# A graph network kernel: the GEMM of the random-feature stage laid between its feature steps, and the edge counts in two matrices

**Trace summary.** The page is one execution under the profiler, slowest core; times in us unless marked ns, Lnnn a source line. Parts: engine busy times, 40 slices in busy tenths (PEclk is TensorE's granted clock), DMA queues, the critical chain, the costliest instruction groups (busy, mean ns, idle before and its releaser), DMA issues. The chain is left out here.

```text
span 2742.5 us, 34028 instructions
## 1 busy us (share of the span) xinstructions
PE 2232.4 (81%) x12813; PEld 2012.9 (73%) x12813; DVE 1081.8 (39%) x1427; ACT 536.6 (20%) x878; POOL 1277.0 (47%) x727
## 2 busy tenths in 40 slices
PE   5799989539496365799988988988599985699997
PEld 3799978339496354799966666666399985698897
DVE  5777757421225884411144344444611213111111
ACT  1322213210101011100033333333200002122221
POOL 2487878431272036566488888885122300121111
PEclk7899999769797576899999799999799985799999
DMA  7355565768710011332266676674331228487963
GB/s 270 157 119 114 105 165 115 57 153 156 149 32 16 6 40 39 126 77 58 67 213 213 218 221 217 218 224 144 125 148 52 95 101 333 150 281 260 325 212 54
DMA packets 256155, 399.44 MB, mean 146 GB/s; under 512 B 145063, under 2 KB 177598, under 8 KB 249026
## 3 DMA queue, kind: packets, MB, share of 16 engines
q1 hardware_dynamic: 76626, 251.84, 27.0%
q0 software_dynamic: 148176, 58.56, 14.2%
q10 hardware_dynamic: 31264, 87.87, 9.4%
HBM read 247.96 MB, written 162.13 MB: 150 GB/s over the span
## 5 line engine op out<-in xcount | busy, mean ns | idle before, releaser
L75 PE MATMUL ps<-rh,wh 128*128 128x418 f32 x1344 | 495.2, 368 | 141.2 <-DVE rl L1117 114.5
L76 PE MATMUL ps<-rl,wh 128*128 128x418 f32 x1344 | 480.9, 358 | 0.0
L77 PE MATMUL ps<-rh,wl 128*128 128x418 f32 x1344 | 480.2, 357 | 0.0
L218 POOL DMA_INDIRECT cnt_flat<-edge_counts x160 | 324.0, 2025 | 236.8 <-DMA cnt_flat<-edge_counts 174.6
L210 POOL DMA_INDIRECT w_flat<-edge_weights x160 | 334.7, 2092 | 188.4 <-DMA w_flat<-edge_weights 100.2
L75 PE MATMUL ps<-wh,rh 128*128 128x256 f32 x1280 | 364.1, 284 | 33.5 <-POOL rl L553 20.8
L75 PEld LDWEIGHTS ps<-rh,wh 128*128 128x128 f32 x1344 | 259.9, 193 | 155.9 <-issue 107.8
L76 PE MATMUL ps<-wl,rh 128*128 128x256 f32 x1280 | 362.9, 283 | 0.0
L77 PE MATMUL ps<-wh,rl 128*128 128x256 f32 x1280 | 362.7, 283 | 0.0
L75 PEld LDWEIGHTS ps<-wh,rh 128*128 128x128 f32 x1280 | 243.7, 190 | 34.7 <-issue 21.0
L76 PEld LDWEIGHTS ps<-rl,wh 128*128 128x128 f32 x1344 | 260.7, 194 | 9.1 <-issue 5.8
(11 more groups left out here) (304 smaller groups left out, 3600.6 us busy)
## 6 DMA issues: line engine op xcount, KB each, us to landing
raw<-moe SPq DMA_DIRECT2D x64, 512.0 KB, 5.3
moe_hi<-wh SPq DMA_DIRECT2D x64, 512.0 KB, 2.6
moe_lo<-wl SPq DMA_DIRECT2D x64, 512.0 KB, 4.1
expert_high<-moe_hi SPq DMA_DIRECT2D x16, 1376.0 KB, 16.0
expert_low<-moe_lo SPq DMA_DIRECT2D x16, 1376.0 KB, 20.1
w_flat<-wl POOLq DMA_DIRECT2D x4, 4096.0 KB, 39.1
w_flat<-w_flat POOLq DMA_DIRECT2D x3, 4096.0 KB, 33.6
expert_high<-moe_hi SPq DMA_DIRECT2D x8, 1536.0 KB, 24.9
```

Source lines behind the costliest of these rows:

```text
L75: pe.matmul(out, lh, rh, start=first, stop=False)
L76: pe.matmul(out, lh, rl, start=False, stop=False)
L77: return pe.matmul(out, ll, rh, start=False, stop=last)
L218: pool.indirect_dma_start(out=cnt_flat[:, :], out_offset=bass.IndirectOffsetOnAxis(ap=self.c_index[:, t:t + 1], axis=0), in_=self.count[:, ...
```

**Timings so far.**

| stretch, us | what runs | TensorE busy | GpSimd busy | VectorE busy | clock | DMA share |
|---|---|---|---|---|---|---|
| 860 to 1010 (150) | second layernorm, start of the int8 product | 65.0 | 32.9 | 125.5 | 0.60 | 0.09 |
| 1010 to 1337 (327) | end of it, third layernorm, node-major product | 271.4 | 205.6 | 101.1 | 0.88 | 0.26 |
| 1337 to 1946 (609) | random features | 533.7 | 459.7 | 265.6 | 0.91 | 0.62 |
| 1946 to 2180 (234) | graph stage | 206.7 | 59.9 | 64.6 | 0.92 | 0.34 |

**Computes.**

```python
xn = _layernorm(x)
x = x + _L1_gnn_ref(xn, edge_index, W, b) + _L1_mix_ref(xn[None], ...)[0]
x = x + _L1_ffn_ref(_layernorm(x)[None], ...)[0]

# _L1_gnn_ref: normalised neighbour sum
h = jnp.einsum('nd,od->no', x, W) + b
norm = deg_inv_sqrt[row] * deg_inv_sqrt[col]
out = jax.ops.segment_sum(norm[:, None] * h[col], row, num_segments=num_nodes)

# _L1_mix_ref: 16 heads of 64, 256 random features
def _kernel_features(x, random_matrix):
    return (jax.nn.elu(jnp.einsum('bhsd,dm->bhsm', x, random_matrix)) + 1.0) / 16
q_prime, k_prime = _kernel_features(q, random_matrix), _kernel_features(k, random_matrix)
kv = jnp.einsum('bhsm,bhsd->bhmd', k_prime, v)
out = jnp.einsum('bhsm,bhmd->bhsd', q_prime, kv)
normalizer = jnp.maximum(jnp.einsum('bhsm,bhm->bhs', q_prime, k_prime.sum(axis=2))[..., None], 1e-6)
out = (out / normalizer).transpose(0, 2, 1, 3).reshape(B, S, D) @ Wo + bo
```

**Patch.** The GEMM of a pair is cut into six chunks of one bank (two banks in turn) and eight steps each. The last two chunks of a pair are laid between its key-feature steps, and the first four of the next pair between its query-feature pieces; the first pair's first four run ahead. VectorE moves each chunk out by itself, and the division by the normaliser is spread over three pieces. Features use fewer banks. The loops over pairs are written out. GpSimd splits the two weight tiles of a pair at its start and before the fifth expert piece, and makes its count additions at the pair's end.

The counts go into two matrices in turn, so that an addition waits for the one before the last. The shares are now `sparse` 16, `ffn8` 32, `vh` 72 (11 after each of the first three items, then 3), `fa` 40. Both matrices are zeroed, and in the graph stage GpSimd issues a DMA per row that adds the second matrix's row to the first's in SBUF.

```diff
+C_CHAINS = 2
...
-        cnt_flat = dram("cnt_flat", [TT * P * NT + P, 1])
-        cnt_s = cnt_flat[0:TT * P * NT, :].rearrange("(j p f) o -> j p (f o)", p=P, f=NT)
+        cnt_flat = [dram(f"cnt_flat{n}", [TT * P * NT + P, 1]) for n in range(C_CHAINS)]
+        cnt_s = [c[0:TT * P * NT, :].rearrange("(j p f) o -> j p (f o)", p=P, f=NT) for c in cnt_flat]
...
             def add_counts(self, pool, groups):
 
                 for t in groups:
-                    if t:
-                        pool.wait_ge(c_added, 16 * t)
-                    pool.indirect_dma_start(out=cnt_flat[:, :], out_offset=bass.IndirectOffsetOnAxis(ap=self.c_index[:, t:t + 1], axis=0),
-                                            in_=self.count[:, t:t + 1], in_offset=None, compute_op=ALU.add).then_inc(c_added, 16)
+                    c = t % C_CHAINS
+                    if t >= C_CHAINS:
+                        pool.wait_ge(c_added[c], 16 * (t // C_CHAINS))
+                    pool.indirect_dma_start(out=cnt_flat[c][:, :], out_offset=bass.IndirectOffsetOnAxis(ap=self.c_index[:, t:t + 1], axis=0),
+                                            in_=self.count[:, t:t + 1], in_offset=None, compute_op=ALU.add).then_inc(c_added[c], 16)
 
...
-                    sp.dma_start(cnt_s[:, :, :].rearrange("j p f -> p j f"),
-                                 zero_row.rearrange("p (j f) -> p j f", j=1).broadcast_to([P, TT, NT])).then_inc(c_zeroed, 16)
+                    for counts in cnt_s:
+                        sp.dma_start(counts.rearrange("j p f -> p j f"),
+                                     zero_row.rearrange("p (j f) -> p j f", j=1).broadcast_to([P, TT, NT])).then_inc(c_zeroed, 16)
...
             def scalar(self, act, load_x=None):
                 for k in range(3):
-                    act.dma_start(tmp[:, k, :], cnt_s[k]).then_inc(self.got[k], 16)
+                    act.dma_start(tmp[:, k, :], cnt_s[0][k]).then_inc(self.got[k], 16)
                 for k in range(TT):
                     act.wait_ge(self.scaled, k + 1)
                     act.copy(high_of(k), tmp[:, k % 3, :]).then_inc(self.high, 1)
                     if 1 <= k <= TT - 3:
                         act.wait_ge(self.low, k)
-                        act.dma_start(tmp[:, (k + 2) % 3, :], cnt_s[k + 2]).then_inc(self.got[(k + 2) % 3], 16)
+                        act.dma_start(tmp[:, (k + 2) % 3, :], cnt_s[0][k + 2]).then_inc(self.got[(k + 2) % 3], 16)
+
+            def gpsimd(self, pool):
+                for k in range(TT):
+                    pool.wait_ge(self.got[k % 3], 16 * (k // 3 + 1))
+                    pool.dma_start(tmp[:, k % 3, :], cnt_s[1][k], accum_op=ALU.add).then_inc(self.whole[k % 3], 16)
 
             def tensor(self, pe):
...
-                        dve.wait_ge(self.got[k % 3], 16 * (k // 3 + 1))
+                        dve.wait_ge(self.whole[k % 3], 16 * (k // 3 + 1))
...
+                        beside(pool, m + 1)
...
+            Q_TURN = 5
 
             def turn_of(n):
-                return n // PARTS * TURNS + n % PARTS
+                u = n % PARTS
+                return n // PARTS * TURNS + (1 + u if u < Q_TURN - 1 else 2 + u)
...
+            CHUNKS = 6
+            K_STEPS = (7, 2, 1, 1, 1, 1, 1, 1, 1, 0)
+            Q_STEPS = (6, 6, 5, 5, 5, 5)
+
+            def chunk_bank(g):
+
+                return ps[:, 6 + g % 2, 0:CH]
 
...
-                b = (6, 1, 3)[j % 3]
+                b = (1, 3)[j % 2]
...
-                return ((6, 7), (0, 5))[x // 2 % 2][x % 2]
+                return (5, 0)[x % 2]
...
+                    def halve_item(p, q):
+                        at, size = TURNS * p + (Q_TURN if q else 0), ITEM if p < KT - 1 else 5 * P
+                        pool.wait_ge(chunk_done, CHUNKS * p + 3 * q + 3)
+                        halve(at, wh[:, q, 0:size], wl[:, q, 0:size])
+
...
                     pool.sem_inc(split, 2)
                     for p in range(KT):
-                        for n in range(PARTS * p, PARTS * p + PARTS):
-                            at, size = turn_of(n), MOE_PIECES[n][2]
-                            pool.wait_ge(raw_in[at % 2], 16 * (at // 2 + 1))
+                        halve_item(p, 0)
+                        for u in range(PARTS):
+                            n = PARTS * p + u
+                            if u == Q_TURN - 1:
+                                halve_item(p, 1)
                             if n >= 2:
                                 pool.wait_ge(m_out[n % 2], 32 * (n // 2))
-                            halve(at, m_high[n % 2][:, 0:size], m_low[n % 2][:, 0:size])
-                            beside(pool, (PARTS + 2) * p + n % PARTS)
-                        for q in range(2):
-                            at, size = TURNS * p + PARTS + q, ITEM if p < KT - 1 else 5 * P
-                            pool.wait_ge(raw_in[at % 2], 16 * (at // 2 + 1))
-                            pool.wait_ge(used, 2 * p + q + 1 + 2)
-                            halve(at, wh[:, q, 0:size], wl[:, q, 0:size])
-                            beside(pool, (PARTS + 2) * p + PARTS + q)
-                    pool.wait_ge(c_added, 16 * ET)
+                            size = MOE_PIECES[n][2]
+                            halve(turn_of(n), m_high[n % 2][:, 0:size], m_low[n % 2][:, 0:size])
+                        beside(pool, p)
+                    for c in range(C_CHAINS):
+                        pool.wait_ge(c_added[c], 16 * (ET // C_CHAINS))
...
+                    def gemm_step(g, k):
+
+                        p, t = g // CHUNKS, g % CHUNKS
+                        c, slot = t % 3, t // 3
+                        if k == 0:
+                            if c == 0:
+                                pe.wait_ge(split, 2 + TURNS * (p - 1) + (Q_TURN if slot else 0) + 1 if p else slot + 1)
+                            if g >= 2:
+                                pe.wait_ge(chunk_out, g - 1)
+                        f, tokens = slice(P * k, P * k + P), slice(CH * c, CH * c + CH)
+                        last = mm3(pe, chunk_bank(g), wh[:, slot, f], wl[:, slot, f], rh[:, k, tokens], rl[:, k, tokens],
+                                   k == 0, k == KT - 1)
+                        if k == KT - 1:
+                            last.then_inc(chunk_done, 1)
+
...
+                    for g in range(4):
+                        for k in range(KT):
+                            gemm_step(g, k)
+                    for p in range(KT):
+                        beside_k = [(CHUNKS * p + t, k) for t in (4, 5) for k in range(KT)]
+                        beside_q = [(CHUNKS * (p + 1) + t, k) for t in range(4) for k in range(KT)] if p < KT - 1 else []
+                        pe.wait_ge(chunk_out, CHUNKS * p + 3)
+                        for j in range(TT):
+                            w = TOKS[j]
+                            if j >= 2:
+                                pe.wait_ge(kfeat, p * TT + j - 1)
+                            elif p:
+                                pe.wait_ge(att, p * 3 - 1 + j)
+                            for h in range(2):
+                                r = slice(HD * h, HD * h + HD)
+                                last = pe.matmul(k_bank(w, j)[:, h, :], k_t[r, P * j:P * j + w], rm[r, :], start=True, stop=True)
+                            last.then_inc(kproj, 1)
+                            for _ in range(K_STEPS[j]):
+                                gemm_step(*beside_k.pop(0))
+                            if j >= 1:
+                                kv_product(p, j - 1)
+                        kv_product(p, TT - 1)
+                        for y in range(PIECES // 2):
+                            c, mh = y // 2, y % 2
+                            pe.wait_ge(chunk_out, CHUNKS * p + 3 + c + 1)
+                            if y == 0:
+                                pe.wait_ge(tables, p + 1)
+                            for h in range(2):
+                                r = slice(HD * h, HD * h + HD)
+                                pe.matmul(ps[:, q_bank(2 * y + h), 0:CH], rm[r, P * mh:P * mh + P],
+                                          q_t[r, CH * c:CH * c + CH], start=True, stop=True).then_inc(qproj, 1)
+                            for _ in range(Q_STEPS[y] if beside_q else 0):
+                                gemm_step(*beside_q.pop(0))
+                            out_product(p, 2 * y)
+                            out_product(p, 2 * y + 1)
 
...
+                    def evict(g):
+                        p, t = g // CHUNKS, g % CHUNKS
+                        dst, b = (k_t, 2) if t < 3 else (q_t, 3)
+                        c = t % 3
+                        dve.wait_ge(chunk_done, g + 1)
+                        dve.tensor_scalar(dst[:, CH * c:CH * c + CH], chunk_bank(g), bcol[:, b, p:p + 1], None, ALU.add)\
+                           .then_inc(chunk_out, 1)
+
...
+                    for g in range(4):
+                        evict(g)
+                    for p in range(KT):
```

(157 more changed lines are left out.)

89 lines of the change are left out of this document (17 added, 72 removed).

**After the run.** New time over old: 1.0182, so slower.

The changed kernel took 2785.4 us, the median of four (2779.2 to 2791.5), against 2730.4 us before: a ratio of 1.0182 (95% interval 1.0136 to 1.0228). It is slower by about 55 us. The forecast was 2700 us with a range up to 2742 us.

The account below looks back on a forecast made before the run. It took the random-feature stage as the bound, TensorE and GpSimd both nearly full. 2728.7 - 75 + 30 + 18 + 3 = 2705 us, stated as 2700 because TensorE may do better; range 2655 to 2742 us.

Parts of the forecast that it names:

- Gain of the feature stage: Random-feature stage: the GEMM laid between feature steps hides TensorE's waits, about 61 us a pair; stage 609 to 534 us, 75 saved.
- The loads of expert tiles: Random-feature stage, GpSimd: tile loads no longer hidden behind additions, so 5 us allowed a split; in the contrary case 6 us.
- The prediction's sum for GpSimd: Random-feature stage: 88 splits at 5 us and 40 additions left, about 515 us, close to TensorE's time.
- Additions ahead of the row splits: Node-major stage: 33 instead of 9 additions in the first three items start the row splits about 30 us late: +30 us.
- Accumulating transfers: Graph stage, ten count rows: about 7 us per turn of three buffers, a little over three turns, partly hidden: +18 us.
- Second zeroing: Zeroing a second matrix, together with the additions between the int8 products, costs +3 us.
- The way to the other side: Feature stage gains only 40 us, GpSimd waiting for expert weights; late splits and transfers cost 60: 2749 us, no separate chance.

**Why the prediction was wrong.**

**The cause.** The kernel became slower because serving the edge counts from two matrices, with their additions moved, costs about 89 us, while the new random-feature stage gains about 33. The costs are 37.5 us in the node-major stage, where more additions run ahead of work that TensorE waits for, 36.7 us in the graph stage, where each row gets an accumulating transfer, about 12 us for zeroing the second matrix, and 2.5 us in the int8 stage, which is no more than single traces of it differ by. The gain is 22 us measured with the new feature stage alone (one matrix, the additions where they were: 2706.6 us against 2728.8 us), and some 10 us more from the additions moved out of that stage. The parts close: from 2706.6 us, adding 36.8 (gained back when the moved additions of the node-major stage were laid later), 36.7 (gained back in the graph stage without the transfers), 10.7 (zeroing twice) and 2.5, less 10.4, gives 2782.9 us; the changed kernel took 2785.4 us. Some of these terms are medians and some stages of single traces, so the sum is good to some 10 us.

**Gain of the feature stage: forecast 75 us, measured 31 to 44.** The prediction said that a head pair takes 73.6 us, that some 14 us of it is waiting or work at the lower clock, and that the GEMM laid between the feature steps hides this, down to 61 us. The direction was right: TensorE now has the GEMM to do where it waited for VectorE and ScalarE. The size failed, and this is the largest miss of the sum. First, 73.6 us is a mean over six pairs, one of which took 83.7 us at a clock of 0.78; the others take about 71.7 us, and a second trace of the same kernel has only such pairs and 586.0 us for the stage instead of 599.1. Second, the waits to be hidden were fewer. In a pair of 71.6 us TensorE was busy 63.3 us and idle 8.3; in a new pair of 64.8 us it is busy 62.0 and idle 2.8. So 61 us a pair was less than TensorE's busy time alone, and a pair gains 6.9 us. Third, not every part of the stage gains. The first pair now carries four of the six GEMM chunks of the second, and its row is stored 98.7 us after the stage's start, against 81.7 and 79.6 before. The last pair has no GEMM behind it: its six query pieces start 6 to 7 us apart (1913.3, 1919.5, 1925.4, 1932.7, 1939.8, 1947.1 us), TensorE waits for the features of each, and from the first piece to the end of the stage it takes 49.9 us against 36.3 before. Against the trace without a slow pair the stage gains 31.3 us, against the other 44.4.

The loads of expert tiles, which I had feared as a second limit, set nothing: GpSimd waits 66.9 us in all for them, but also 5.4 to 6.4 us for TensorE in each full pair. The prediction's sum for GpSimd was also off: 88 splits at 5 us and 84 us of additions make 524 us, not 515. Nothing hangs on it, as with all 88 additions back in the stage it took 565.1 us, and its last attention row came 553.1 us after its start against 550.7.

**Additions ahead of the row splits: forecast 30 us, measured 37.5.** The prediction said that 33 instead of 9 additions, at 2.28 us each, run before GpSimd can make the low halves of the activation rows (the row splits), for which TensorE's first product waits. That was right, and shown: one addition takes 2.3 us, and the product waited 47.8 us for the row splits instead of 10.4. With the same 72 additions in the stage, but only 9 of them ahead of the row splits, the stage was back at 304.3 us (303.9 before).

**Accumulating transfers: forecast 18 us, measured 36.7.** The prediction took about 7 us a transfer, paid once per turn of three buffers, over "a little more than three turns, partly hidden". The transfer was sized well (a median of 7.7 us measured). The step that failed is the number of turns and the hiding. ScalarE reloads a buffer with row k + 2 only after it has waited for row k, so the ten rows come in five groups of 3, 2, 2, 2 and 1, which follow one another 13 to 17 us apart, and the last row is scaled 72.3 us into the stage instead of 37.9. Nothing of it was hidden: with the transfers left out the graph stage was back at 169.5 us. On the price of one transfer, the Trainium skill (DMA: Bandwidth & Descriptors, "Anatomy of one DMA — SWDGE (gpsimd) path") gives for a DMA issued from GpSimd a fit of 2.0 us plus the bytes over 436 GB/s. For 627 KB that makes an estimate of 3.5 us; the accumulating transfer, issued from GpSimd, landed in 7.7 us, about double. The plain load of the same size, issued from ScalarE, landed in 3.9 us, and in 5.1 in the trace of the kernel before.

**Second zeroing: forecast within a term of 3 us, measured about 12.** The prediction gave 3 us to the zeroing and the additions between the int8 products together, without a reason, and that step failed too. The first weight tile was issued on the same queue behind two writes of 6270 KB instead of one, and ScalarE waited 23.4 us for it instead of 4.5. From the issue of the zeroing to the int8 product are on average 12.4 us more, though single traces vary (492.5 to 501.4 us with one zeroing, 499.6 to 519.0 with two). With the zeroing issued twice in the kernel that had the new feature stage alone, the time rose by 10.7 us. The Trainium skill (DMA: Bandwidth & Descriptors, "Queues, rings and completion order") says that on each DMA engine descriptors are consumed in ring order; the later landing of a tile behind the zeroing, in all five traces that have two zeroing writes, agrees with that. No run moved the tile to another queue, so a mere sharing of the DMA engines isn't ruled out.

**The way to the other side.** The prediction named 2749 us as the strongest case, with a feature gain of 40 us because GpSimd waits for loads and stores, and 60 us for the splits and transfers. The gain came out near that, but not for that reason, as GpSimd did not set the pace. The cost was 74 us for the two, and the zeroing was missing from it.

**What stays open.** Zeroing twice in the kernel before cost some 30 us in its timed runs, against 10.7 us in the kernel with the new stage. Its trace has two pairs at the lower clock, 12 us each, where the two traces of the unchanged kernel have one and none. If its timed runs are like its trace, that is most of what the zeroing doesn't explain. But what brings the clock down in some pairs, whether the second zeroing made it more frequent, and whether the new stage is proof against it was not tested.

**What to carry to other kernels.**

When work is taken off a full engine and put elsewhere, the price is set by what that engine does next in the new place: 24 additions moved ahead of work that TensorE waits for cost 37 us, and behind it nothing. Before splitting a chain in two, price what joins the halves, since a transfer put into a loop of few buffers is paid once per turn, and count the turns from the reload rule of the loop. Read the time of a repeated step from each repetition and not from their mean: here one of six pairs, 12 us longer at a lower clock, went into the mean from which the gain was forecast. Test the two halves of such a change apart: here one gained 22 us alone, and the other lost more.

**What was unexpected in the hardware.**

An accumulating transfer of 627 KB from DRAM into SBUF landed 7.7 us after its issue, a plain one of the same size in 3.9 us (5.1 us in the kernel before). A second zeroing write of 6270 KB delayed the 512 KB tile behind it on the same queue by 19 us (a wait of 23.4 against 4.5 us). The cast of a 128x1024 tile on GpSimd shows 1.05 us when it follows a split or an idle time and about 1.85 us right behind an indirect addition, in both kernels. The longer record overlaps the addition: the cast begins 1.2 us after the addition's start, and the addition shows 2.0 us. So with the additions no longer between the splits its mean fell from 1758 to 1047 ns, though the work is the same.

The granted clock fell while TensorE was nearly always busy. In the first trace of the kernel before it was 0.50, the lower level of 1.2 GHz, from 1535 to 1559 us, with TensorE busy in 24.0 of these 24 us. Just before, from 1529 to 1532 us, TensorE had been busy 1.95 of 3 us at full clock, and before that all of 1517 to 1529 us. In the second trace the same steps of that pair ran at 1.00.
